# Joining eight pieces of work into one stage of half-tile steps, with the attention sums passed through memory

## The chip, the cores and the metric

One core of one Trainium2 chip runs the whole program. The metric is the device time of one execution in microseconds; three runs of the kernel before are given by their median, and one execution was profiled. The engines are TensorE (PE, whose weight loads are shown as PEld), VectorE (DVE), ScalarE (ACT), GpSimd (POOL) and SyncE (SP). Each runs its own program in order, and they meet at semaphores only.

## What is computed

Two layers work on 2048 tokens of 256 numbers, that is 16 tiles of 128 tokens. Each tile holds two sequences of 64 tokens. Layer 0 is an attention over the channels and a mixture of 32 experts of which each token takes 6. Layer 1 is a linear attention against a context of the same length, gated, and a dense network of 1024 hidden units with 4-bit weights. The part that the change touches is:

```
x  = x + tanh(g_ffn[0]) * (sum over a token's 6 experts of weight * expert(norm(x)) + shared)
n  = layernorm(x)
q  = feature(n @ Wq.T);  gate = sigmoid(n @ Wg.T + bg)         feature(v) = v + 1 if v > 0 else exp(v)
k, v = split(ctx @ Wkv.T);  k = feature(k)                     16 heads of 16
attn = (q @ sum_s k_s v_s) / (q @ sum_s k_s + 1e-6)            per sequence and head
x  = x + tanh(g_xattn[1]) * ((attn * gate) @ Wo.T)
```

## The kernel before

The program is a row of blocks; a block ends when all engines are done with it. Behind `experts`, which leaves one row for each token and expert in `y_dram`, four blocks follow.

**Combination and norm** (`transposed_norm`, L584, called at L1814). POOL gathers six rows for each token of a tile with six indirect DMAs into `yk` (L1230), and DVE adds them to `c.X` with their weights, one after the other (L1239). After four tiles the layer norm of those tiles follows (`norm_parts`, L469): DVE takes the statistics (L193, L196), ACT makes the reciprocal deviation with Ln and Exp (L564, L566) and the normalised tile `xn` (L573; POOL makes every fourth one, L525), PE transposes it (L554), ACT rounds it to `XH` (L578) and DVE takes the rest `XL` (L514). `prepare_weights` stands beside this: PE fills 13 banks of PSUM with the transposed, dequantised weights, and ACT and DVE split them into `WH` and `WL` (L1321, L1337). The order is a list of stages with lags (`staggered`, L65): step s runs each stage's function for the pair that is due.

**Queries and gates** (`queries_and_gates`, L1393). For each of four chunks of 512 tokens PE makes four banks, each from six matmuls of 512 columns (`product`, L615: high by high, high by low, low by high). DVE and ACT turn them into `QF` and `GATE`.

**Linear attention** (`linear_attention`, L1465). Sixteen tiles go through a pipeline of six steps (`pipelined`, L42): ACT rounds the context (L1588) and POOL takes the rest `cl` (L1515), PE makes keys and values (six matmuls), ACT makes `minus`, `vals` and `exp_k` (L1595 to L1600), DVE makes `keys` (L1616), PE makes the sums over each sequence (L1543), DVE masks them by head into `sums` (L1624, L1627), PE multiplies them with the queries (L1555), DVE divides (L1634 to L1638), PE turns the result back (L1565), DVE multiplies with the gate (L1646), ACT and DVE split the product (L1606, L1651), PE multiplies it with Wo, and DVE adds the result to `c.X` (L1656).

**Feed forward** (`feed_forward`, L1662). It starts with a layer norm of its own.

SP loads weights and stores; in the first of these blocks it only loads two small factors.

## Time and profile before

| what | us |
|---|---|
| median of 3 runs (lowest to highest) | 886.87 (886.0 to 887.4) |
| the profiled execution, its time | 885.42 |
| its span, first to last instruction | 883.3 |
| PE busy in the span | 667.7 (76%) |
| DVE busy | 540.0 (61%) |
| ACT busy | 384.8 (44%) |
| POOL busy | 354.6 (40%) |

The mean granted clock of TensorE is 0.864 of full speed. Busy shares are means over stages with different limits, so the table says little by itself; the rows below are taken stage by stage. In the profile a time in brackets is what the engine stood idle before an instruction, with what released it.

### The profile page before, as it was taken

To read this page: it belongs to the slowest core of one execution; us is meant where nothing else is said; L and a number is where in the kernel's file an instruction comes from. 1 tells how busy PE (TensorE), PEld (TensorE's weight loads), DVE (VectorE), ACT (ScalarE), POOL (GpSimd) and SP (SyncE) were. 2 spreads that over 40 slices of the span, in tenths; PEclk is the share of its full clock that TensorE was granted. 3 is DMA by queue.
4 is the path that set the end of the run, shared out by engine and by line. 5 is a ranking of instruction groups with operands and counts; after the bars stand their busy time and mean duration, and the time that the engine had idled before them with its cause. 6 is when DMAs were issued, how large, how long until landed. Compare 5 with 4: busy or idle time off the path is not lost. (4 is left out here: it accounts for less than half of the span.)

```text
span 883.3 us, 15412 instructions
## 1 busy us (share of the span) xinstructions
PE 667.7 (76%) x4249; PEld 472.2 (53%) x4250; DVE 540.0 (61%) x1365; ACT 384.8 (44%) x735; POOL 354.6 (40%) x456
## 2 busy tenths in 40 slices
PE   2799999966777599999999940240549799689997
PEld 1344444424555478888887730120327588467775
DVE  4778999866788755555555443454444377764443
ACT  2699999956245134433443330110123455353231
POOL 4734333005343556666665357777720232010000
PEclk9799999996799689999999975555558999889999
DMA  5323322203970137786667833333310000000001
GB/s 190 92 65 109 97 82 73 61 2 124 246 184 0 42 120 209 208 250 173 169 172 153 138 99 101 101 96 95 95 30 1 0 1 0 1 1 24 21 2 47
DMA packets 85421, 81.13 MB, mean 92 GB/s; under 512 B 30272, under 2 KB 75152, under 8 KB 85376
## 3 DMA queue, kind: packets, MB, share of 16 engines
q1 hardware_dynamic: 73744, 49.21, 18.7%
q0 software_dynamic: 11344, 31.34, 14.9%
q8 instruction: 25, 0.41, 0.2%
q14 instruction: 20, 0.16, 0.1%
q10 hardware_dynamic: 288, 0.00, 0.0%
HBM read 55.48 MB, written 25.03 MB: 91 GB/s over the span
## 5 line engine op out<-in xcount | busy, mean ns | idle before, releaser
L1088 POOL DMA_INDIRECT xg<-xn_dram,token_of x127 | 122.2, 962 | 84.5 <-PE ps L1136 76.9
L390 ACT ACTIVATE probs<-ps 128x1024 f32<-128x1024 f32 x128 | 129.1, 1021 | 9.1 <-PE ps L338 2.3
L1145 PE MATMUL ps<-gate_up_w,xt 128*128 x508 | 108.9, 339 | 11.0 <-issue 7.4
L1230 POOL DMA_INDIRECT yk<-y_dram,slot x96 | 96.8, 1009 | 46.3 <-issue 28.1
L1145 PEld LDWEIGHTS ps<-gate_up_w,xt 128*128 128x128 f32 x508 | 83.6, 198 | 24.8 <-issue 14.6
L1187 DVE COPY xt<-ps 128x256 f32<-128x256 f32 x127 | 53.9, 424 | 68.7 <-PE ps L1136 68.6
L554 PE MATMUL ps<-ident,xattn_xn 128*128 128x128 f32 x32 | 8.7, 428 | 104.0 <-ACT xattn_xn L573 104.0
L352 PE MATMUL ps<-probs,vals 128*32 128x256 f32 x1024 | 81.4, 391 | 0.1
L1239 DVE SCALAR_TENSOR_TENSOR X<-yk,weight_of,X 128x256 f32<-128x256 f32 x96 | 46.6, 485 | 56.6 <-DMA yk<-y_dram,slot 53.8
L338 PE MATMUL ps<-q,k_head 128*128 128x256 f16 x512 | 78.2, 276 | 1.6 <-ACT probs L390 1.6
L1160 PE MATMUL ps<-down_w,ht 96*128 x254 | 77.5, 388 | 0.2 <-ACT y L1177 0.2
L1177 ACT COPY y<-ps 128x256 f32<-128x256 f32 x127 | 47.3, 372 | 55.5 <-PE ps L1160 55.5
L338 PEld LDWEIGHTS ps<-q,k_head 128*128 128x128 f16 x512 | 40.8, 98 | 56.7 <-issue 45.2
L1171 ACT ACTIVATE silu<-ps 128x96 f32<-128x96 f32 x127 | 31.8, 250 | 86.4 <-PE ps L1145 86.4
L554 PEld LDWEIGHTS ps<-ident,xattn_xn 128*128 128x128 f32 x32 | 6.3, 223 | 105.1 <-ACT xattn_xn L573 105.1
L564 ACT ACTIVATE rstd<-stats,eps 128x4 f32<-128x4 f32 x12 | 3.6, 297 | 127.4 <-DVE stats L196 127.4
L1136 PE MATMUL ps<-ident,xg 128*128 128x128 f32 x254 | 50.9, 283 | 8.9 <-DMA xg<-xn_dram,token_of 8.7
L1199 DVE COPY ht<-ps 96x128 f32<-96x128 f32 x127 | 36.5, 287 | 21.0 <-PE ps L1153 15.9
L1757 DVE CAST hh<-hid 128x512 fp32r<-128x512 f32 x32 | 13.9, 435 | 51.6 <-ACT hid L1734 51.6
L1136 PEld LDWEIGHTS ps<-ident,xg 128*128 128x128 f32 x254 | 35.9, 146 | 15.2 <-DMA xg<-xn_dram,token_of 6.8
L1734 ACT ACTIVATE hid<-ps,b_up 128x512 f32<-128x512 f32 x32 | 21.7, 689 | 50.4 <-PE ps L620 50.2
L290 POOL TENSOR_TENSOR split<-xn,inverse 128x256 f16<-128x256 f32 x16 | 15.5, 966 | 69.2 <-ACT inverse L382 59.2
(259 smaller groups left out, 1576.4 us busy)
## 6 DMA issues: line engine op xcount, KB each, us to landing
y_dram<-y SPq DMA_DIRECT2D x127, 128.0 KB
split_dram<-split SPq DMA_DIRECT2D x16, 256.0 KB, 2.1
k<-split_dram SPq DMA_DIRECT2D x64, 64.0 KB, 1.9
q<-split_dram SPq DMA_DIRECT2D x64, 64.0 KB, 2.0
gate_up_w<-L_ffn_wg SPq DMA_DIRECT2D x16, 192.0 KB, 4.5
gate_up_w<-L_ffn_wu SPq DMA_DIRECT2D x16, 192.0 KB, 5.1
down_w<-L_ffn_wd SPq DMA_DIRECT2D x8, 384.0 KB, 5.5
X<-x SPq DMA_DIRECT2D x4, 512.0 KB, 8.3
```

What stands on the lines that cost most here:

```text
L338: mm = nc.tensor.matmul(scores(w % 2)[:, h, k, :], k_head[:, r4, m, j, k * P:(k + 1) * P], q4[:, r4, j, :], start=(k == 0), stop=(k == KT ...
L352: mm = nc.tensor.matmul(mix(r)[32 * j:32 * j + 32, m // 2, :], vals[:, r4, k, m, j, :], probs[:, w - k + j // 2, j % 2, k, :], start=(m % ...
L390: nc.scalar.activation(probs[:, w, :, :, :], scores(w % 2), ACT.Exp, scale=ALPHA).then_inc(exped, 1)
L1088: pool.indirect_dma_start(out=xg[:, b % RING, :], out_offset=None, in_=xn_dram, in_offset=bass.IndirectOffsetOnAxis(ap=plan.token[:, b:b + ...
L1136: mm = nc.tensor.transpose(x_turn(r)[:, k, :], xg[:, r % RING, k * P:(k + 1) * P], c.ident[:, :])
L1145: mm = nc.tensor.matmul(gate_up(r), xt[:, r % RING, k, :], w.gate_up[:, bass.ds(e, 1), k, :].rearrange("p a f -> p (a f)"), start=(k == 0) ...
L1160: nc.tensor.matmul(result(r), ht[:, r % RING, :], w.down[:, bass.ds(e, 1), :].rearrange("p a d -> p (a d)"), start=True, stop=True).then_i ...
L1177: nc.scalar.copy(y[:, r, :], result(r)).then_inc(y_ready, 1)
L1187: nc.vector.tensor_copy(xt[:, r, :, :], x_turn(r)).then_inc(x_lifted, 1)
L1199: nc.vector.tensor_copy(ht[:, r, :], h_turn(r)).then_inc(h_lifted, 1)
L1230: pool.indirect_dma_start(out=yk[:, t % 2, k, :], out_offset=None, in_=y_dram, in_offset=bass.IndirectOffsetOnAxis(ap=plan.slot[:, t, k:k ...
L1239: nc.vector.scalar_tensor_tensor(out=c.X[:, t, :], in0=yk[:, t % 2, k, :], scalar=plan.weight[:, k, t:t + 1], in1=c.X[:, t, :], op0=ALU.mu ...
```

## The change

`transposed_norm`, `combine_parts`, `prepare_weights`, `queries_and_gates` and the first half of `linear_attention` become one block, `combine_and_project`; the rest of `linear_attention` becomes the block `attend`. The masked sums of each tile go to a buffer in device memory, `sums_dram`, in the first block and come back in the second. The engines of the first block follow a timetable of 44 steps; a step has half a tile, three of the 96 gathers. Each function has a step for its n-th piece: the weights at step n // 2, the keys and values of tile u at `kv_at(u)` = 8 + 3 * u // 2 (so 8, 9, 11, 12, 14, ... 30), the statistics of chunk c at 8 c + 7, the norm of pair p at 8 * (p // 2) + 9 + p % 2, and the queries and gates at `out_at(n)` = 12, 14, 20, 22, 28, 30, 36, 38. Within a step an engine runs the functions in the order of its list. The weights' factors are loaded two loads earlier, in `experts`; some tensors move, and `part` of `experts` is single instead of double. `rstd` loads a table of ACT before and another after its two instructions. The whole block is written out without loops.

```diff
+def timetable(steps, stages):
+    for step in range(steps):
+        for n, at, f in stages:
+            for k in range(n):
+                if at(k) == step:
+                    f(k)
...
+def combine_and_project(nc, c, i, w, plan, y_dram, sums_dram):
...
+        kv = lambda u: c.ps[:, 2 + u % 2, :]
+        total = c.ps[:, 4:6, 0:2 * (P + 1)].rearrange("p k (e n) -> p k e n", e=2)
+        q_bank, g_bank = c.ps[:, 6, :], c.ps[:, 7, :]
...
+        HALF = TOP // 2
+        STEPS = 2 * NT + 12
+        fill_at = lambda n: n // 2
+        kv_at = lambda u: 8 + 3 * u // 2
+        later = lambda at, by: lambda k: at(k) + by
+        stats_at = lambda ch: 8 * ch + 7
+        pair_at = lambda p: 8 * (p // 2) + 9 + p % 2
+        out_at = lambda n: 8 * (n // 2) + 12 + 2 * (n % 2)
...
+            def gather(half):
+                t = half // 2
+                for k in range(HALF * (half % 2), HALF * (half % 2 + 1)):
+                    if t >= 2:
+                        pool.wait_ge(mixed, TOP * (t - 2) + k + 1)
+                    pool.indirect_dma_start(out=yk[:, t % 2, k, :], out_offset=None, in_=y_dram,
+                                            in_offset=bass.IndirectOffsetOnAxis(ap=plan.slot[:, t, k:k + 1], axis=0)
+                                            ).then_inc(fetched[half % 4], 16)
+            def context_low(u):
+                pool.wait_ge(ch_ready, u + 1)
+                nc.gpsimd.tensor_tensor(clo[:, u % 2, :, :], c.CT[:, u, :, :], chi[:, u % 2, :, :].bitcast(F32),
+                                        ALU.subtract).then_inc(cl_ready, 1)
...
+            timetable(STEPS, [(NT, later(kv_at, -1), context_low), (2 * NT, lambda h: h, gather), (1, lambda _: 1, set_rows)])
...
+            def keep(u):
+                sp.wait_ge(sums_ready, u + 1)
+                sp.dma_start(sums_dram[u], sums[:, u % 2, :, :, :].rearrange("p k e n -> p (k e n)")).then_inc(kept[u % 2], 16)
...
+            def mix(half):
+                t = half // 2
+                dve.wait_ge(fetched[half % 4], 16 * HALF * (half // 4 + 1))
+                for k in range(HALF * (half % 2), HALF * (half % 2 + 1)):
+                    if k:
+                        dve.wait_ge(mixed, TOP * t + k)
+                    nc.vector.scalar_tensor_tensor(out=c.X[:, t, :], in0=yk[:, t % 2, k, :], scalar=plan.weight[:, k, t:t + 1],
+                                                   in1=c.X[:, t, :], op0=ALU.mult, op1=ALU.add).then_inc(mixed, 1)
+            def stats(ch):
+                dve.wait_ge(mixed, TOP * (4 * ch + 4))
+                layernorm_stats(nc, dve, c, bn, bn_ready, stats_ready, range(4 * ch, 4 * ch + 4))
...
+            def mask_sums(u):
+                dve.wait_ge(summed, u + 1)
+                if u >= 2:
+                    dve.wait_ge(kept[u % 2], 16 * (u // 2))
...
+            def feature(n):
+                dve.wait_ge(q_exp_ready, n + 1)
+                nc.vector.scalar_tensor_tensor(out=c.QF[:, n % 2, 512 * (n // 2):512 * (n // 2) + 512], in0=q_bank, scalar=0.0,
+                                               in1=exp_q[:, n % 2, :], op0=ALU.max, op1=ALU.add).then_inc(q_done, 1)
...
+            timetable(STEPS, [(BANKS, fill_at, weight_low), (NT, later(kv_at, 2), mask_sums), (NT // 2, later(pair_at, 1), norm_low),
+                              (2 * NT, lambda h: h, mix), (CH, later(stats_at, 1), offset), (CH, stats_at, stats),
+                              (NT, later(kv_at, 1), key), (2 * CH, out_at, feature), (2 * CH, out_at, gate)])
...
+            def keys_values(u):
+                pe.wait_ge(cl_ready, u + 1)
+                if u == 0:
+                    pe.wait_ge(wl_ready, BANKS)
+                if u >= 2:
+                    pe.wait_ge(vals_ready, u - 1)
+                    pe.wait_ge(keys_ready, u - 1)
+                for k in range(KT):
+                    mm = product(nc, kv(u), (chi[:, u % 2, k, :], clo[:, u % 2, k, :]), (c.WH[:, 3 + k, :], c.WL[:, 3 + k, :]),
+                                 k == 0, k == KT - 1)
+                mm.then_inc(kv_ready, 1)
...
+            def total_heads(u):
+                pe.wait_ge(keys_ready, u + 1)
+                pe.wait_ge(vals_ready, u + 1)
+                if u >= 1:
+                    pe.wait_ge(sums_ready, u)
...
+            def project(n):
+                cols = slice(512 * (n // 2), 512 * (n // 2) + 512)
+                pe.wait_ge(low_ready, 2 * (n // 2) + 2)
+                for m, out, before, ready in ((0, q_bank, q_done, q_ready), (1, g_bank, tanh_ready, g_ready)):
+                    if n:
+                        pe.wait_ge(before, n)
+                    for k in range(KT):
+                        of = slice(k * D + (n % 2) * P, k * D + (n % 2 + 1) * P)
+                        mm = product(nc, out, (c.WH[:, m, of], c.WL[:, m, of]), (c.XH[:, k, cols], c.XL[:, k, cols]),
+                                     k == 0, k == KT - 1)
+                    mm.then_inc(ready, 1)
...
+            timetable(STEPS, [(BANKS, fill_at, fill), (NT, later(kv_at, 2), total_heads), (2 * CH, out_at, project),
+                              (NT, kv_at, keys_values), (NT // 2, pair_at, turn_norm)])
...
+            def rstd(ch):
+                act.wait_ge(stats_ready, 4 * ch + 4)
+                nc.scalar.preload_act_table_set(EXP_SET)
+                nc.scalar.activation(c.rstd[:, four(ch)], c.stats[:, four(ch), 1], ACT.Ln, bias=c.eps[:, 0:1]).then_inc(log_ready, 1)
+                act.wait_ge(log_ready, ch + 1)
+                nc.scalar.activation(c.rstd[:, four(ch)], c.rstd[:, four(ch)], ACT.Exp, scale=-0.5).then_inc(rstd_ready, 1)
+                nc.scalar.preload_act_table(ACT.Exp)
...
+            def context_high(u):
+                if u >= 2:
+                    act.wait_ge(kv_ready, u - 1)
+                nc.scalar.copy(chi[:, u % 2, :, :], c.CT[:, u, :, :]).then_inc(ch_ready, 1)
+            def key_value(u):
+                act.wait_ge(kv_ready, u + 1)
+                if u >= 2:
+                    act.wait_ge(summed, u - 1)
+                if u == 0:
+                    act.wait_ge(rows_set, 4)
+                nc.scalar.activation(minus[:, u % 2, :], kv(u)[:, 0:D], ACT.Relu, scale=-1.0)
+                for e in range(2):
+                    last = nc.scalar.mul(vals[:, u % 2, :, e, 0:P], halves(kv(u)[:, D:2 * D]), rows[:, e:e + 1])
+                last.then_inc(vals_ready, 1)
+                act.wait_ge(vals_ready, u + 1)
+                nc.scalar.activation(exp_k[:, u % 2, :], minus[:, u % 2, :], ACT.Exp, scale=-1.0).then_inc(exp_ready, 1)
+            def curves(n):
+                act.wait_ge(q_ready, n + 1)
+                if n >= 2:
+                    act.wait_ge(q_exp_ready, n - 1)
+                nc.scalar.activation(below[:, n % 2, :], q_bank, ACT.Relu, scale=-1.0)
+                act.wait_ge(g_ready, n + 1)
+                if n >= 2:
+                    act.wait_ge(gate_done, n - 1)
+                nc.scalar.activation(tanh_g[:, n % 2, :], g_bank, ACT.Tanh, bias=c.half_bg[:, n % 2:n % 2 + 1],
+                                     scale=0.5).then_inc(tanh_ready, 1)
+                act.wait_ge(tanh_ready, n + 1)
+                if n >= 2:
+                    act.wait_ge(q_done, n - 1)
+                nc.scalar.activation(exp_q[:, n % 2, :], below[:, n % 2, :], ACT.Exp, scale=-1.0).then_inc(q_exp_ready, 1)
...
+            timetable(STEPS, [(BANKS, fill_at, weight_high), (CH, later(stats_at, 1), rstd), (NT, later(kv_at, 1), key_value),
+                              (NT, later(kv_at, -2), context_high), (NT // 2, pair_at, normed),
+                              (NT // 2, later(pair_at, 1), norm_high), (2 * CH, out_at, curves)])
...
+def attend(nc, c, sums_dram):
...
+                    sp.wait_ge(quotient_ready, t - RING + 1)
+                sp.dma_start(sums[:, t % RING, :, :, :].rearrange("p k e n -> p (k e n)"), sums_dram[t]).then_inc(sums_in[t % RING], 16)
...
+            staggered([(0, NT, divide), (2, NT, turn_back), (4, NT, project)])
...
+            staggered([(1, NT, quotients), (3, NT, gate), (5, NT, add), (3, NT, low)])
...
+        sums_dram = nc.dram_tensor("sums_dram", (NT, P, KT * 2 * NUM_DEN), F32, kind="Internal").ap()
         y_dram = nc.dram_tensor("y_dram", (BLOCKS * P, D), F32, kind="Internal").ap()
         with ExitStack() as held:
-            plan = plan_tensors(nc, held)
-            layer1 = raw_weights(nc, held, i)
             with ExitStack() as early:
+                plan = plan_tensors(nc, early, held)
+                layer1 = raw_weights(nc, held, i)
                 w = expert_weights(nc, early)
                 route(nc, c, i, w, plan, xn_dram, layer1.lowest)
                 experts(nc, c, w, plan, xn_dram, y_dram, layer1)
             c.WH, c.WL = sb("WH", [P, 13, 512], F32R), sb("WL", [P, 13, 512], F32R)
             c.half_bg, c.b_up, c.gated_b_down = sb("half_bg", [P, KT]), sb("b_up1", [P, HID // P]), sb("gated_b_down", [P, KT])
-            with ExitStack() as early:
-                transposed_norm(nc, c, "xattn1_", prepare_weights(nc, early, c, i, layer1), combine_parts(nc, early, c, plan, y_dram))
-        with ExitStack() as late:
-            c.QF = late.enter_context(nc.sbuf_tensor("QF", [P, KT, TOK], F32))
-            c.GATE = late.enter_context(nc.sbuf_tensor("GATE", [P, KT, TOK], F32))
-            queries_and_gates(nc, c)
-            linear_attention(nc, c)
+            over = lambda name, shape, at: nc.alloc_sbuf_tensor_at(name, shape, F32, offset=layer1.lowest + at)
+            c.QF, c.GATE, c.below = over("QF", [P, KT, TOK], 0), over("GATE", [P, KT, TOK], 16384), over("below", [P, 2, 512], 32768)
+            combine_and_project(nc, c, i, layer1, plan, y_dram, sums_dram)
+            attend(nc, c, sums_dram)
         feed_forward(nc, c, out)
```

## Rows read from the trace of the kernel before

**Rows 1.** Windows, stage by stage: start:end, length, each engine's busy time, clock, DMA.
```profile
514.50:666.60 152.10, 45.39 (x150) 29.16 (x150) 71.76 (x155) 21.89 (x47) 101.76 (x100) 0.52 0.29 84
666.60:692.60 26.00, 23.89 (x96) 19.30 (x96) 13.57 (x24) 11.08 (x17) 0.02 (x1) 0.92 0.00 1
692.60:766.40 73.80, 67.24 (x416) 52.93 (x416) 49.85 (x144) 32.56 (x96) 18.49 (x39) 0.98 0.00 1
```

**Rows 2.** Timeline of POOL in the combination: start, us, engine, line.
```profile
515.20 2.46 POOL L1230 DMA_INDIRECT yk<-y_dram,slot  x1 [15.85 <-POOLq L1062]
...
578.95 1.23 POOL L525 TENSOR_SCALAR xattn_xn<-X,stats,rstd 128x256 f32<-128x256 f32 x1
580.35 1.03 POOL L1230 DMA_INDIRECT yk<-y_dram,slot  x1 [0.17 <-issue]
...
644.08 0.94 POOL L1230 DMA_INDIRECT yk<-y_dram,slot  x1 [0.30 <-issue]
```

**Rows 3.** Groups of instructions: the subtraction that POOL makes in the linear attention.
```profile
L1515 POOL TENSOR_TENSOR cl<-CT,ch 128x256 fp32r<-128x256 f32 x16 | 11.7, 735 | 38.2 <-ACT ch L1588 38.2
```

**Rows 4.** The gathers of L1230, issue to landing.
```profile
DMA to landing us min/median/max: 2.7/2.8/4.2
```

**Rows 5.** Timeline of the combination: one tile mixed, then statistics and deviation.
```profile
549.83 3.09 DVE L1239 SCALAR_TENSOR_TENSOR X<-yk,weight_of,X 128x256 f32<-128x256 f32 x6 [4.67 <-DMA yk<-y_dram,slot]
...
552.95 1.41 DVE L193 BATCH_NORM_STATS2 xattn_bn<-X 128x6 f32<-128x256 f32 x4
...
554.80 0.30 ACT L564 ACTIVATE rstd<-stats,eps 128x4 f32<-128x4 f32 x1 [34.77 <-DVE stats L196]
555.13 0.21 ACT L566 ACTIVATE rstd<-rstd 128x4 f32<-128x4 f32 x1
```

**Rows 6.** Timeline of ACT: a table load and what follows it.
```profile
514.50 1.28 ACT L611 ACT_TABLE_LOAD   x1 [2.25 <-PEq L1062]
515.80 0.20 ACT L1312 ACTIVATE half_bg<-bg 128x2 f32<-128x2 f32 x1
```

**Rows 7.** Timeline of ACT in the linear attention: one tile's keys and values.
```profile
717.31 0.38 ACT L1595 ACTIVATE minus<-ps 128x256 f32<-128x256 f32 x1 [1.91 <-PE ps L620]
...
718.30 0.42 ACT L1600 ACTIVATE exp_k<-minus 128x256 f32<-128x256 f32 x1
...
718.90 0.42 ACT L1588 CAST ch<-CT 128x256 fp32r x1
```

**Rows 8.** Timeline of PE: 512-column matmuls, then a tile's sums and its successor.
```profile
668.73 0.63 PE L619 MATMUL ps<-XL,WH 128*128 128x512 f32 x1
...
669.16 0.63 PE L620 MATMUL ps<-XH,WL 128*128 128x512 f32 x1
...
714.74 1.14 PE L1543 MATMUL ps<-vals,keys 128*128 128x258 f32 x4
...
715.52 0.58 PE L618 MATMUL ps<-WH,ch 128*128 128x512 f32 x1
```

**Rows 9.** Windows in the routing stage (columns as in rows 1).
```profile
258.00:270.00 12.00, 8.72 (x73) 6.62 (x72) 10.07 (x10) 7.54 (x11) 6.61 (x4) 1.00 0.01 2
```

**Rows 10.** Timeline of the feed forward's norm: first deviation, then first low part.
```profile
768.29 0.30 ACT L564 ACTIVATE rstd<-stats,eps 128x4 f32<-128x4 f32 x1 [0.60 <-DVE stats L196]
...
772.30 0.69 DVE L514 TENSOR_TENSOR XL<-ps,XH 128x512 fp32r<-128x512 f32 x1 [0.80 <-ACT XH L578]
```

**Rows 11.** Timeline of ACT in the queries and gates: two gate banks.
```profile
679.65 1.25 ACT L1456 ACTIVATE tanh_g<-ps,half_bg 128x512 f32<-128x512 f32 x2
```

**Rows 12.** Timeline of one of the last tiles of the linear attention.
```profile
758.48 0.17 DVE L1634 TENSOR_SCALAR den<-ps 128x16 f32<-128x16 f32 x1
...
759.32 0.41 DVE L1651 TENSOR_TENSOR gl<-gated,gh 128x256 fp32r<-128x256 f32 x1
...
760.36 0.42 DVE L1646 TENSOR_TENSOR gated<-ps,GATE 128x256 f32<-128x256 f32 x1
...
760.82 0.41 ACT L1606 CAST gh<-gated 128x256 fp32r<-128x256 f32 x1 [2.53 <-DVE gated L1646]
```

**Rows 13.** DMA issues, KB each, us from issue to landing.
```profile
split_dram<-split SPq DMA_DIRECT2D x16, 256.0 KB, 2.1
```

More of the change, by code:

```diff
@@ L499, in stats @@
             if s % 2 == 0:
-                if mixing is not None:
-                    for t in range(2 * s, 2 * s + 4):
-                        mixing.vector(dve, t)
-                    dve.wait_ge(mixing.mixed, TOP * (2 * s + 4))
                 layernorm_stats(nc, dve, c, bn, bn_ready, stats_ready, range(2 * s, 2 * s + 4))
@@ L1474, in linear_attention @@
         sums = sb("sums", [P, 2, KT, 2, NUM_DEN])
-        qs = sb("qs", [P, 2, KT, P])
-        den, inv_den = sb("den", [P, KT, HEADS_HALF]), sb("inv_den", [P, KT, HEADS_HALF])
+        below = c.below
+        fetched = [sem(f"fetched{r}") for r in range(4)]
+        mixed, bn_ready, stats_ready, rstd_ready, shift_ready = (
+            sem("mx_" + n) for n in ("mixed", "bn_ready", "stats_ready", "rstd_ready", "shift_ready"))
+        xn_ready, turned, high_ready, low_ready, log_ready = (
+            sem("mx_" + n) for n in ("xn_ready", "turned", "high_ready", "low_ready", "log_ready"))
@@ new lines, in combine_and_project @@
+        halves = lambda ap: ap.rearrange("p (k n) -> p k n", k=KT)
+        pair = lambda p: slice(2 * p, 2 * p + 2)
+        four = lambda ch: slice(4 * ch, 4 * ch + 4)
+        BANKS, HT = 13, HID // P
+        HALF = TOP // 2
[6 more added lines that the diff above has]
+        out_at = lambda n: 8 * (n // 2) + 12 + 2 * (n % 2)
@@ new lines, in combine_and_project, with _, set_rows @@
+        block = ctx.enter_context(nc.Block())
+        @block.gpsimd
+        def _(pool):
+            def gather(half):
[10 more added lines that the diff above has]
+                                        ALU.subtract).then_inc(cl_ready, 1)
+            def set_rows(_):
+                nc.gpsimd.memset(rows[:, :], 1.0).then_inc(rows_set, 1)
+                pool.wait_ge(rows_set, 1)
+                nc.gpsimd.affine_select(out=rows[:, :], in_=rows[:, :], compare_op=ALU.is_ge, fill=0.0, base=0,
+                                        pattern=[[-SEQ, 2]], channel_multiplier=1).then_inc(rows_set, 1)
+                pool.wait_ge(rows_set, 2)
+                nc.gpsimd.affine_select(out=rows[:, :], in_=rows[:, :], compare_op=ALU.is_ge, fill=0.0, base=SEQ - 1,
+                                        pattern=[[SEQ, 2]], channel_multiplier=-1).then_inc(rows_set, 1)
+                pool.wait_ge(rows_set, 3)
+                for r in range(2):
+                    for e in range(2):
+                        last = nc.gpsimd.tensor_copy(vals[:, r, :, e, P], rows[:, e:e + 1].to_broadcast([P, KT]))
+                last.then_inc(rows_set, 1)
+            timetable(STEPS, [(NT, later(kv_at, -1), context_low), (2 * NT, lambda h: h, gather), (1, lambda _: 1, set_rows)])
@@ L1477, in linear_attention @@
+def attend(nc, c, sums_dram):
+    with ExitStack() as ctx:
+        sb, sem = scope(nc, ctx)
+        RING = 4
+        sums = sb("sums_in", [P, RING, KT, 2, NUM_DEN])
+        den, inv_den = sb("den", [P, 2, KT, HEADS_HALF]), sb("inv_den", [P, 2, KT, HEADS_HALF])
         att, gated = sb("att", [P, 2, D]), sb("gated1", [P, 2, D])
         gh, gl = sb("gh", [P, 2, KT, P], F32R), sb("gl", [P, 2, KT, P], F32R)
-        rows_set, ones_set = sem("la_rows_set"), sem("la_ones_set")
-        ch_ready, cl_ready, kv_ready, minus_ready, exp_ready = (
-            sem("la_" + n) for n in ("ch_ready", "cl_ready", "kv_ready", "minus_ready", "exp_ready"))
@@ L1482, in linear_attention @@
-        keys_ready, vals_ready, summed, sums_ready, q_ready = (
-            sem("la_" + n) for n in ("keys_ready", "vals_ready", "summed", "sums_ready", "q_ready"))
+        sums_in = [sem(f"sums_in{r}") for r in range(RING)]
         quotient_ready, den_ready, inv_ready, att_ready, turned = (
@@ L1580, in _ @@
         @block.scalar
         def _(act):
-            act.wait_ge(rows_set, 3)
-            act.wait_ge(ones_set, 1)
-            def context_high(t, r):
-                if past(t, 2):
-                    act.wait_ge(kv_ready, t - 1)
-                nc.scalar.copy(ch[:, r, :, :], c.CT[:, t, :, :]).then_inc(ch_ready, 1)
-            def key_value(t, r):
-                act.wait_ge(kv_ready, t + 1)
-                if past(t, 2):
-                    act.wait_ge(summed, t - 1)
-                nc.scalar.activation(minus[:, r, :], kv(r)[:, 0:D], ACT.Relu, scale=-1.0).then_inc(minus_ready, 1)
-                for e in range(2):
-                    last = nc.scalar.mul(vals[:, r, :, e, 0:P], halves(kv(r)[:, D:2 * D]), rows[:, e:e + 1])
-                last.then_inc(vals_ready, 1)
-                act.wait_ge(minus_ready, t + 1)
-                nc.scalar.activation(exp_k[:, r, :], minus[:, r, :], ACT.Exp, scale=-1.0).then_inc(exp_ready, 1)
```

531 lines of the change are left out of this document (214 added, 317 removed).

## The prediction

> **What bounds the kernel now.** I first read the windows by stage [rows 1], where the reader is to see three different limits in a row. In the combination (152.1 us) no engine that computes is busy half of the time; POOL is, with 101.8 us, and PE has 45.4 us of work at a clock of 0.52. In the queries and gates (26 us) and in the linear attention (73.8 us) PE is the engine that is always busy, 23.9 and 67.2 us. Then I read the timeline of POOL [rows 2]: the 96 gathers leave from 515.20 to 645.02, 129.8 us, one each 1.26 us (0.95 and a gap of 0.30), and POOL hardly waits. So the combination lasts as long as POOL issues, plus 21.6 us from the last gather to its end, while PE, ACT and DVE have room. The groups, the landing times and a few timelines give the price of each hop [rows 3 to 8, 10 to 12].
>
> **What is removed.** The 26.0 us of the queries and gates and the part of the attention that makes keys, values and sums no longer stand behind the combination. Both need PE only where POOL bounds, so they can be covered; the question is what their chains do to POOL.
>
> **What POOL has to issue.** It loses the normalisation of every fourth tile. Two of the four stand between gathers, and each costs 1.23 + 0.17 of gap in place of a gap of 0.30, so 1.1 us [rows 2]: -2.2 us. It gets 16 subtractions for the context, 0.735 us each [rows 3] with the same exchange of gaps, 0.6 us: +9.7 us. The eight tiny instructions of `set_rows` I price between nothing and two such subtractions, and take 0.6 us. That is 129.8 - 2.2 + 9.7 + 0.6 = 137.9 us if POOL never waits. A step of three gathers is then 3.8 us long, and 4.5 us with a subtraction in it.
>
> **Where POOL waits.** The subtraction for tile u stands on POOL at step `kv_at(u)` - 1, ahead of that step's gathers, so whatever it waits for holds the gathers too. It needs `context_high(u)`, which ACT runs one step earlier, behind the `rstd` and the `key_value(u - 2)` of its own list. A step is no common clock: DVE can begin `mix(s)` only when the last gather of step s has landed, 2.8 us after its issue [rows 4], so 1.8 us after POOL has gone on to step s + 1, and ACT and PE hang on DVE. Prices: half a mix 3.09 / 2 = 1.55; statistics of four tiles 1.85; Ln and Exp 0.55 [rows 5]; a table load 1.28 [rows 6]; `key_value` 1.41, with one hop more 1.5; `context_high` 0.42 [rows 7], and a key like it. On PE a 512-column matmul takes 0.43 us at half clock (at 668.73) [rows 8], so `keys_values` (6) 1.4 to 2.6 and `project` (12) 2.7 to 5.1 us at full and half clock, and the sums 0.78 [rows 8] to 1.56. The granted clock in the combination is 0.52 [rows 1]; PE will have well over twice the work there, and in the routing stage it held 1.00 at 8.7 us busy in 12 [rows 9], so both ends stay open.
>
> - Behind a `rstd`: landing 1.8 + mix 1.55 + statistics 1.85 + two loads with Ln and Exp 3.1 + `key_value` 1.5 + `context_high` 0.4 = 10.2 us. POOL gives it steps 8 and 9 (8.3 us) before step 10: wait 1.9. Before step 17 it gives only step 16 (4.5): 5.7. Before step 25 only step 24 (3.8): 6.4.
> - Behind `project`, at step 22: landing 1.8, mix 1.55, key 0.4, sums 0.8 to 1.6, `project` 2.7 to 5.1, `keys_values` 1.4 to 2.6, `key_value` 1.5, `context_high` 0.4 = 10.6 to 15.0, against steps 20 and 21 (8.3): wait 2.3 to 6.7; I take 4, a little under the middle, as PE is busy there for most of the time. The like chain before step 16 is swallowed by that of step 17.
> - The same without `project`, before steps 13, 19 and 28: 7.9 to 9.9 against 8.3, so 0 to 1.6 each; I take 0.5 each.
> - DVE is in order too: `feature` and `gate` stand in step 14 ahead of the mix of step 15, and `norm_low` in step 18 ahead of its mix: 0 to 2 us each, taken as 1.
>
> That is 1.9 + 5.7 + 6.4 + 4 + 1.5 + 2 = 21.5 us; by the bounds 16 to 30. If all work kept its covers, POOL would wait for nothing; that is a rival below.
>
> The Trainium skill, "ScalarE: Activation LUTs", section "What ACT_TABLE_LOAD costs", says that a switch of table set costs a drain beside the load, about 2.66 us in all, and tells authors to finish one set before the next; this speaks against the eight loads of `rstd`. In the row the load takes 1.28 us and the next activation starts 0.02 us after it, so no drain is seen behind it. By the page's figure, an estimate, each of the three waits behind `rstd` and the tail would grow by 2.8 us, 11 us in all.
>
> **The tail.** The last gather leaves at 515.2 + 137.9 + 21.5 = 674.6. Then landing 1.8, mix 1.55, statistics 1.85, a load 1.28, from Ln to the first pair's low part 4.7 (768.29 to 772.99) [rows 10], the second load 1.28, the second pair 1.7 (an estimate from the ACT work of 1.1 and a 0.6 split in the same stage), `project(6)` 5.1 (PE comes from idling; 2.7 would be the other end), Tanh and Exp 0.63 each [rows 11] and the feature like a low part 0.69, so 2.0 with hops, `project(7)` 2.7, which must wait for bank 6, and its curves 2.0: 26 us. The block ends at about 700.6, the next begins 0.3 later. Before, the gates were done at 692.6 [rows 1]: 8 us later than before.
>
> **The attention that is left.** DVE gets per tile: den to att and into the next instruction 0.84 (758.48 to 759.32) [rows 12], gate to the end of ACT's rounding 0.87 (760.36 to 761.23, in which the add of the previous tile hides), and the low part 0.41: 2.1 us. PE's part, 67.2 / 16 = 4.2 us a tile less 1.4 for keys and values and 0.8 for the sums, is 2.0 at full clock, just below that. 16 x 2.1 = 34; ahead of it the first sums come back from memory (2.1 us for a transfer of 256 KB [rows 13]; these are 272 KB) and the first products at half clock, 4 to 5 us; behind it the last tile's way out, 4 us: 43 us, between 40 and 46. The loads after the first have four buffers, so 8 us, and are hidden; the stores of `sums_dram`, some 4.5 MB over 150 us, are hidden in engines that are at 0.29 now [rows 1]; without that cover each landing would be later by up to 1.4 us, the most that a gather takes now over the median [rows 4].
>
> `part` in one buffer and two more loads in `experts` I cost at nothing: the six rounds are in order on DVE anyway, and the transfers are hidden behind the experts' PE work; uncovered they are below 2 us.
>
> **Sum.** 701 + 43 = 744 against 766.4 [rows 1]: -22.4 us. The profiled execution (885.42, span 883.3) is 1.45 below the median of 886.87; on the median's scale the forecast is 864.5, and by the waits' bounds alone 859 to 873.
>
> **Rivals.** (a) *The hops are hidden, POOL never waits.* For it: every function has a step of its own, and no engine's work in a step is longer than the step. Against: the sums above, for which one step is too short. It gives 864.5 - 21.5 = 843, with 838 to 850 around it. (b) *The table switches cost twice the load.* If ACT stands still once more for 1.28 us at each of the two switches of a `rstd`, the three waits behind it and the tail grow by 2.6 us each, 10 us: 875. The row of the load, with 0.02 us behind it, is against it [rows 6]. This is the case that the skill's page describes. (c) *More hops are late:* PE stays at half clock and the DVE waits in front of the mixes last, so waits of 32 to 40 us: 875 to 883. For it: the clock of 0.52 in the same stage; against: well over twice the PE work there. (d) *Slower than before.* PE runs in order, so `keys_values(u)` stands behind the sums of u - 1; if each of the eight pairs of tiles then makes POOL wait, and not four of them, the covered work is paid again at POOL's place. From 22.4 + 21.5 = 44 us of waits on, 5.5 a pair, it is slower: 890. Nothing in the prices reaches 5.5 without a `project` or a `rstd` in the pair. (e) *The gain and the waits cancel*, within 0.2%, which is about what a measurement of this kernel can tell from no change: waits of 42 to 46 us.
>
> **Chances.** Forecast (859 to 873) 0.47; (a) 0.20; (b) 0.08; (c) 0.16; (d) 0.06; (e) 0.03. So faster 0.91, same 0.03, slower 0.06. The range for 8 in 10 takes most of (a), all of (b) and half of (c): 841 to 878.
>
> **What would show it.** In the profile after, POOL's groups would show gathers and subtractions with idle time released by ACT's rounding of the context, some 20 us, in pieces of 5 to 7 at two of the statistics and 2 to 7 at step 22; from first to last gather some 159 us; from the last gather to the end of the block 26; the attention 43 us with DVE nearly always busy; feed forward as before, 116.9. Wrong would be: no such idle time on POOL (a), gaps beside the table loads (b), PE's clock at 0.5 through the block (c), idle time at every pair (d), or gathers slower than 1.26 us beside the new stores.

## The result and the profile after

The changed kernel takes 877.86 us (median of 4 runs, 874.71 to 880.29) against 887.13 us (4 runs, 886.0 to 888.32) of the kernel before: a ratio of 0.9893, 95% interval 0.9852 to 0.9935. It is faster by 9.3 us, about 1%, where 22.4 were forecast. The profiled execution took 875.75 us, with a span of 874.0 us.

The windows of the changed kernel answer to [rows 1]. The cuts are the first work of the block, the end of POOL's gathers of step 6, the first subtraction, the end of the last gather, the end of the block and the start of the feed forward.

```profile
514.70:545.00 30.30, 27.15 (x90) 17.17 (x90) 17.94 (x27) 8.50 (x16) 23.44 (x28) 0.62 0.30 87
545.00:556.80 11.80, 10.77 (x29) 6.63 (x28) 3.12 (x6) 2.16 (x5) 0.07 (x2) 0.50 0.04 11
556.80:687.70 130.90, 75.94 (x248) 55.28 (x248) 68.77 (x163) 57.80 (x127) 84.00 (x91) 0.76 0.34 104
687.70:715.70 28.00, 15.24 (x40) 10.30 (x40) 9.50 (x26) 10.30 (x17) 0.00 (x0) 0.70 0.07 25
715.70:757.00 41.30, 33.67 (x256) 24.33 (x256) 30.91 (x96) 6.49 (x16) 0.00 (x0) 0.88 0.38 110
757.00:874.00 117.00, 101.83 (x448) 80.64 (x448) 52.79 (x112) 40.35 (x69) 4.89 (x4) 0.94 0.05 18
```

In the second row POOL does next to nothing for 11.8 us while PE is busy for 10.77 of them at a clock of 0.50. The timeline of POOL, which answers to [rows 2], shows where it stands. These are the last gather of step 6, the eight subtractions with a wait of their own (line 1306), and the last gather.

```profile
544.01 1.03 POOL L1300 DMA_INDIRECT yk<-y_dram,slot  x1 [0.30 <-DVE X L1356]
556.78 0.73 POOL L1306 TENSOR_TENSOR cl<-CT,ch 128x256 fp32r<-128x256 f32 x1 [11.73 <-ACT ch L1535]
...
571.48 0.73 POOL L1306 TENSOR_TENSOR cl<-CT,ch 128x256 fp32r<-128x256 f32 x1 [2.17 <-ACT ch L1535]
...
585.67 0.74 POOL L1306 TENSOR_TENSOR cl<-CT,ch 128x256 fp32r<-128x256 f32 x1 [1.60 <-ACT ch L1535]
...
602.57 0.73 POOL L1306 TENSOR_TENSOR cl<-CT,ch 128x256 fp32r<-128x256 f32 x1 [4.29 <-ACT ch L1535]
...
610.53 0.72 POOL L1306 TENSOR_TENSOR cl<-CT,ch 128x256 fp32r<-128x256 f32 x1 [3.61 <-ACT ch L1535]
...
636.57 0.73 POOL L1306 TENSOR_TENSOR cl<-CT,ch 128x256 fp32r<-128x256 f32 x1 [5.15 <-ACT ch L1535]
...
656.35 0.73 POOL L1306 TENSOR_TENSOR cl<-CT,ch 128x256 fp32r<-128x256 f32 x1 [7.13 <-ACT ch L1535]
...
671.17 0.73 POOL L1306 TENSOR_TENSOR cl<-CT,ch 128x256 fp32r<-128x256 f32 x1 [2.35 <-ACT ch L1535]
...
686.60 1.08 POOL L1300 DMA_INDIRECT yk<-y_dram,slot  x1 [0.30 <-DVE X L1356]
```

These are steps 7, 10, 13, 16, 17, 22, 25 and 28, and the waits add up to 38.0 us. The largest is the first, at a step for which the forecast had no wait. The timeline of all engines around it shows what is late:

```profile
551.21 0.58 ACT L1509 CAST WH<-ps 128x512 fp32r<-128x512 f32 x1 [4.01 <-PE ps L1443]
...
555.81 0.58 ACT L1509 CAST WH<-ps 128x512 fp32r<-128x512 f32 x1 [4.01 <-PE ps L1443]
556.29 0.71 ACT L1535 CAST ch<-CT 128x256 fp32r<-128x256 f32 x2
556.42 0.69 DVE L1348 TENSOR_TENSOR WL<-ps,WH 128x512 fp32r<-128x512 f32 x1 [2.48 <-ACT WH L1509]
...
557.57 0.79 PE L586 MATMUL ps<-WH,ch 128*128 128x512 f32 x1 [1.79 <-POOL cl L1306]
```

ACT runs in order, and in step 6 `weight_high(12)` stands ahead of `context_high(0)`. The 13th bank is filled only at 555.8, so the rounding of a tile that has been in SBUF all along waits for it, and POOL and its gathers wait for that rounding.

### The profile page after: what moved, and what is told of

It is laid out like the page before. It is cut to its first block and busy times, and to the rows that moved or that the text cites. A ratio compares the mean times of both kernels' runs of the same rounds, so it can differ in the third digit from the quotient of the medians.

```text
span 874.0 us, 15177 instructions
## 1 busy us (share of the span) xinstructions
PE 689.7 (79%) x4249; PEld 482.1 (55%) x4250; DVE 538.2 (62%) x1357; ACT 404.7 (46%) x754; POOL 337.8 (39%) x436
## 5 line engine op out<-in xcount | busy, mean ns | idle before, releaser
L1113 PE MATMUL ps<-gate_up_w,xt 128*128 x508 | 107.7, 336 | 11.7 <-issue 8.0
L1300 POOL DMA_INDIRECT yk<-y_dram,slot x96 | 94.5, 984 | 41.2 <-issue 20.0
L1139 ACT ACTIVATE silu<-ps 128x96 f32<-128x96 f32 x127 | 31.8, 250 | 85.8 <-PE ps L1113 85.8
L1356 DVE SCALAR_TENSOR_TENSOR X<-yk,weight_of,X 128x256 f32<-128x256 f32 x96 | 49.0, 510 | 35.6 <-DMA yk<-y_dram,slot 33.4
L1476 PE MATMUL ps<-vals,keys 128*128 128x258 f32 x64 | 27.4, 571 | 48.1 <-DVE keys L1377 48.1
L1476 PEld LDWEIGHTS ps<-vals,keys 128*128 128x128 f32 x64 | 15.7, 270 | 56.6 <-DVE keys L1377 54.4
L586 PE MATMUL ps<-XH,WH 128*128 128x512 f32 (+1 forms) x96 | 42.9, 447 | 3.7 <-DVE QF L1392 2.3
L524 POOL TENSOR_SCALAR ffn_xn<-X,stats,rstd 128x256 f32<-128x256 f32 x8 | 9.8, 1220 | 87.8 <-ACT rstd L563 72.5
```

The lines of the kernel that those rows point to most:

```text
L586: nc.tensor.matmul(out, lh, rh, start=first, stop=False)
L1113: mm = nc.tensor.matmul(gate_up(r), xt[:, r % RING, k, :], w.gate_up[:, bass.ds(e, 1), k, :].rearrange("p a f -> p (a f)"), start=(k == 0) ...
L1300: pool.indirect_dma_start(out=yk[:, t % 2, k, :], out_offset=None, in_=y_dram, in_offset=bass.IndirectOffsetOnAxis(ap=plan.slot[:, t, k:k ...
L1356: nc.vector.scalar_tensor_tensor(out=c.X[:, t, :], in0=yk[:, t % 2, k, :], scalar=plan.weight[:, k, t:t + 1], in1=c.X[:, t, :], op0=ALU.mu ...
```

## The experiments

The comparison of two executions needs one caution. The first gather of the 12 experiments left anywhere between 511.9 and 522.0 us, with the same code ahead of it. So the table counts from the first gather; what lies behind the block varies by no more than 2.5 us (157.3 to 159.8). Ratios are to the kernel before, run on the same chip; the other columns are from the profiled execution: the waits above 0.5 us on POOL between its gathers, the time from the start of the first gather to the start of the last, and from there to the end of the block (tail).

| kernel | us | ratio (95%) | waits | gathers | tail |
|---|---|---|---|---|---|
| changed kernel | 877.9 | 0.9893 (0.9852 to 0.9935) | 38.0 | 171.2 | 29.1 |
| e1 first contexts in step 0 | 870.5 | 0.9823 (0.9793 to 0.9852) | 33.4 | 166.7 | 29.2 |
| e2 subtraction on DVE | 856.9 | 0.9666 (0.9622 to 0.9711) | 22.4 | 143.8 | 38.3 |
| e3 four context buffers | 855.4 | 0.9652 (0.9620 to 0.9685) | 9.5 | 143.8 | 35.1 |
| e4 no table loads | 872.9 | 0.9858 (0.9825 to 0.9891) | 32.9 | 166.7 | 28.9 |
| e5 dense load at the banks | 870.7 | 0.9827 (0.9800 to 0.9854) | 33.0 | 167.2 | 27.4 |
| e6 e3 and dense load | 851.7 | 0.9605 (0.9567 to 0.9643) | 6.1 | 140.2 | 35.4 |
| e7 e3, five banks later | 854.4 | 0.9631 (0.9602 to 0.9660) | 12.0 | 146.2 | 35.5 |
| e8 e3, other banks in the tail | 852.1 | 0.9606 (0.9571 to 0.9640) | 13.5 | 147.6 | 31.5 |
| e9 e1 and dense load | 866.9 | 0.9781 (0.9736 to 0.9826) | 27.5 | 161.2 | 29.2 |
| e10 e6 and e8 | 848.4 | 0.9570 (0.9543 to 0.9596) | 5.7 | 140.8 | 31.8 |
| e11 e10, dense load in the tail | 843.1 | 0.9527 (0.9492 to 0.9562) | 1.1 | 136.6 | 29.2 |
| e12 load of the banks' own kind | 869.8 | 0.9810 (0.9786 to 0.9833) | 30.5 | 164.1 | 27.5 |

How far single executions agree is seen in e3 and e8, whose code up to the last gather's step is the same: 143.8 and 147.6 us. Differences of some 4 us in the column of the gathers are therefore no finding by themselves. The ratios are close too: the intervals of e1 and e5 touch that of the changed kernel, and that of e4 overlaps it. Likewise e9 overlaps with e1 and e5, e10 with e6 and e8, and e11 with e10. Where totals don't separate two kernels, the readings below rest on single waits and clocks in the rows.

**e1, the order on ACT.**

```diff
-                              (NT, later(kv_at, -2), context_high), (NT // 2, pair_at, normed),
+                              (NT, lambda u: 0 if u < 2 else kv_at(u) - 2, context_high), (NT // 2, pair_at, normed),
```

> One part of the change undone: ACT rounds the context of the first two tiles in step 0, ahead of the weight banks, and not in steps 6 and 7 behind them. Theory 1: the wait of 11.73 us at the subtraction of step 7 (ACT's rounding stands behind the 11th to 13th bank) was what the forecast left out, and it stands in the sum one for one: the wait is gone, the others stay, and the kernel takes 866 us instead of 878. Theory 2: the banks themselves are late (the last one is split at 557.11), and the keys wait for all of them, so most of it comes back at step 10: from 557.1 half of two mixes, statistics, two loads with Ln and Exp, the first key_value and the rounding end at about 567, against 571.5 now; the wait at step 10 grows from 2.2 to 9 or 10 us and only 4 to 5 us are left: 873 to 874. Theory 3: POOL's waits are not what sets the end; no change, 878.

The first wait is gone, and the one at step 10 has grown from 2.17 to 9.57 us:

```profile
571.31 0.73 POOL L1306 TENSOR_TENSOR cl<-CT,ch 128x256 fp32r<-128x256 f32 x1 [9.57 <-ACT ch L1535]
```

That is the mechanism of theory 2: first to last gather is 4.5 us shorter, not 11.7. The keys wait for all 13 banks, and most of what was taken from the first wait is met again three steps later. The median, 870.5, lies between the two forecasts (866, and 873 to 874).

**e5 and e12, why the banks take 41 us.** Both add matmuls behind each bank, into a bank of PSUM that nobody reads: e5 four of 512 columns, e12 three of the banks' own kind.

```diff
+                for _ in range(4):
+                    nc.tensor.matmul(c.ps[:, 3, :], c.XH[:, 0, 0:P], c.XH[:, 1, 0:512], start=True, stop=True)
```
```diff
+                for _ in range(3):
+                    nc.tensor.matmul(c.ps[:, 3, 0:P], c.CT[:, 0, 0, :], c.ident[:, :], start=True, stop=True)
```

> The changed kernel with four more matmuls of 512 columns behind each of the 13 weight banks; their result goes to a bank that nobody reads, so they are only load for PE. It asks why the banks take 41 us: in the stretch 535 to 556.8 PE was busy for 20.8 of 21.8 us at a granted clock of 0.50. Theory 1 (busy time alone doesn't give the full clock, denser work does): the clock rises to 1.00, 20 us of banks and 52 x 0.23 us of load end some 8 us earlier than now, and POOL's first wait falls from 11.7 to 3 or 4 us. Theory 2 (the clock stays at one half in this stretch whatever PE does): 52 x 0.43 = 22 us more, the first wait is 30 to 34 us, and the kernel takes about 895 us.

> A control for the dense matmuls: on the changed kernel, three more matmuls behind each bank of the kind that the banks consist of themselves (128 columns, 32-bit, against the identity), about as long as two of the 512-column ones at half clock (3 x 0.3 us). Theory 1 (the added 512-column matmuls raised the clock by their kind, not by more of the same): the clock stays at 0.50 from 525 on, the banks take 13 x 0.9 = 11 to 12 us longer, POOL's first wait is 22 to 24 us, and the kernel takes 885 to 889 us. Theory 2 (any more work behind a bank, in place of a pause in which PE changes from one bank to the next, raises it): as with the dense ones, clock 1.00 and 871 us.

PE in windows of 5 us (length, busy, instructions, granted clock, DMA share, GB/s), first of the changed kernel:

```profile
520.00:525.00 5.00, 2.76 (x14) 1.00 0.35 98
525.00:530.00 5.00, 4.72 (x11) 0.52 0.29 89
535.00:540.00 5.00, 5.00 (x16) 0.50 0.37 106
...
550.00:555.00 5.00, 5.00 (x15) 0.50 0.00 0
```

The same of e5:

```profile
525.00:530.00 5.00, 5.00 (x24) 1.00 0.28 80
535.00:540.00 5.00, 5.00 (x27) 1.00 0.36 105
```

And of e12:

```profile
525.00:530.00 5.00, 4.55 (x24) 1.00 0.30 80
535.00:540.00 5.00, 5.00 (x32) 1.00 0.37 105
```

In the changed kernel PE stood still for 2.52 us ahead of the matmul at 525.28, waiting for DVE to empty a bank; from there on the clock is 0.50 for 30 us, with PE busy without a gap:

```profile
521.61 1.16 PE L1434 MATMUL ps<-ident,up_q 128*128 128x128 f32 x8
525.28 2.07 PE L1431 MATMUL ps<-up_b,up_at 16*128 16x512 f32 x2 [2.52 <-DVE WL L1348]
```

With more work behind each bank the clock stays at 1.00. In e5 the last bank is split 35.6 us after the first gather (551.83 less 516.22) instead of 41.7, and the first wait is 5.29 us; in e12 it is 2.95. So theory 1 of e5 holds for the clock, and theory 1 of e12 falls: the kind of the added matmul is not what did it, since more of the same kind did it too. With the load PE still stood still at this place, for 0.45 us in e12, 1.31 in e6 and 1.56 in e10, and the clock stayed at 1.00, so a pause by itself doesn't bring it down. Whether the shorter pause is the reason, or something else in the denser sequence, was not separated.

**e9, both halves together.** The edits are those of e1 and of e5, with two matmuls instead of four.

> Both halves of the first wait on the changed kernel, with two context buffers as it has: the first two contexts rounded in step 0, and two dense matmuls of 512 columns behind each bank as load for PE. Theory 1 (the 11.7 us have two causes in a row, ACT's order and banks at half clock, and each alone gives back some 5 us only because the other still stands): the first wait is gone, the one at step 10 stays at about 2 us (statistics at 555, tables 558, key_value 559.5, rounding 560, against POOL at 557.5 counted from a first gather at 515.4), POOL waits some 26 us in all, first to last gather 160 us, 866 us. Theory 2 (the two are one cause, undone once): as with either alone, 870 to 871.

Theory 1, nearly to the microsecond: no wait at step 7, 2.18 us at step 10, waits of 27.5 us, 161.2 us of gathers, 866.9 us. In one profiled execution each, e1 shortens the gathers by 4.5, e5 by 4.0 and both by 10.0 us. What decides, as the totals overlap, is the wait that is left: 9.57 us at step 10 in e1, 5.29 at step 7 in e5, and only the 2.18 at step 10 in e9. These are two causes in a row, of which either alone leaves the other standing.

**e2 and e3, no gather behind a chain.** e2 moves `context_low` from POOL to the end of the same step on DVE:

```diff
-            timetable(STEPS, [(NT, later(kv_at, -1), context_low), (2 * NT, lambda h: h, gather), (1, lambda _: 1, set_rows)])
+            timetable(STEPS, [(2 * NT, lambda h: h, gather), (1, lambda _: 1, set_rows)])
...
-                              (NT, later(kv_at, 1), key), (2 * CH, out_at, feature), (2 * CH, out_at, gate)])
+                              (NT, later(kv_at, 1), key), (2 * CH, out_at, feature), (2 * CH, out_at, gate),
+                              (NT, later(kv_at, -1), context_low)])
```

e3 leaves it on POOL and gives the context four buffers, so that ACT rounds the first four tiles in step 0 and each later one two steps earlier; it holds e1's edit in it:

```diff
-        chi, clo = sb("ch", [P, 2, KT, P], F32R), sb("cl", [P, 2, KT, P], F32R)
+        chi, clo = sb("ch", [P, 4, KT, P], F32R), sb("cl", [P, 4, KT, P], F32R)
...
-                              (NT, later(kv_at, -2), context_high), (NT // 2, pair_at, normed),
+                              (NT, lambda u: 0 if u < 4 else kv_at(u) - 4, context_high), (NT // 2, pair_at, normed),
```

> One part of the change done elsewhere: the subtraction that makes cl is moved from POOL to DVE, at the end of the same step, so no gather stands behind the chain of the keys. Theory 1: the gathers were held by these waits (38 us) and by 16 x 0.6 us of issue, and nothing else has become a bound: last gather some 48 us earlier, 830 us. Theory 2: the chain itself (banks at half clock, statistics, tables, project) is the bound, DVE stands in it as POOL did and the gathers wait for the mix of two tiles before: the waits move from POOL's subtraction to POOL's gathers and to DVE, and 10 to 25 us are gained: 853 to 868. Theory 3: DVE, with 16 x 0.41 us more and every mix behind the subtraction, is worse as the place: 878 or more.

> The chain's distance alone: four buffers instead of two for ch and cl, the first four contexts rounded in step 0 and each later one two steps earlier than now, so that the subtraction on POOL finds it three steps old. Nothing else moves. Theory 1: the 38 us of POOL's waits come from ACT's one step of lead only; all but 0 to 8 us of them go: 840 to 848 us, with the POOL gathers at a steady 1.26 us. Theory 2: the chains behind (keys, sums, project on PE, statistics and tables on ACT) need the time whatever POOL does; the waits come back as gathers that wait for a mix, 860 to 870. Theory 3: only the first wait goes, 866.

In e2 the waits move as theory 2 said: 13 gathers wait for DVE's mix, 22.4 us in all, as the one at 624.99:

```profile
624.99 1.07 POOL L1300 DMA_INDIRECT yk<-y_dram,slot  x1 [2.59 <-DVE X L1351]
```

e3 lies between its theories. The waits are down to 9.5 us, near theory 1, but the tail has grown from 29.1 to 35.1 us: the keys, sums and projects are now behind the gathers, and DVE and PE have them to do after the last gather. 27.4 us less of gathers became 21.4 us less of block.

**e4, the table loads.**

```diff
-                nc.scalar.preload_act_table_set(EXP_SET)
-                nc.scalar.activation(c.rstd[:, four(ch)], c.stats[:, four(ch), 1], ACT.Ln, bias=c.eps[:, 0:1]).then_inc(log_ready, 1)
+                nc.scalar.activation(c.rstd[:, four(ch)], c.stats[:, four(ch), 1], ACT.Identity, bias=c.eps[:, 0:1]).then_inc(log_ready, 1)
...
-                nc.scalar.preload_act_table(ACT.Exp)
```

> The two table loads of each rstd are left out; for this the logarithm is replaced by a plain addition of the epsilon, so the reciprocal deviation is not computed (its place, its two instructions and all waits stay). Theory 1: a load costs its 1.28 us and nothing beside it; of the waits behind rstd up to 2.2, 2.6 and 2.6 us go at steps 10, 17 and 25, and 1.3 in the tail: 8 to 9 us, 869 to 870. Theory 2 (a switch costs twice its load): 14 to 18 us, 860 to 864. Theory 3: the loads are hidden behind other work, within 2 us of 878.

The block is 4.7 us shorter from the first gather (195.6 against 200.3), the median 872.9: less than theory 1, which had 8 to 9, and far from theory 2. The waits behind `rstd` themselves went about as theory 1 had them: the one at step 10 is gone (2.17 before), step 17 has 0.91 left of 3.61 and step 25 has 3.83 of 7.13, 8.2 us in all. But steps 13, 16, 19, 22 and 28 together wait 3.0 us more, and the tail is only 0.2 shorter, as ACT now waits there 2.83 us for `mx_shift`, the offset of the norm, which DVE makes. The rows are the subtractions of steps 17, 22 and 25 and that wait in the tail:

```profile
603.39 0.73 POOL L1306 TENSOR_TENSOR cl<-CT,ch 128x256 fp32r<-128x256 f32 x1 [0.91 <-ACT ch L1533]
...
631.36 0.73 POOL L1306 TENSOR_TENSOR cl<-CT,ch 128x256 fp32r<-128x256 f32 x1 [6.14 <-ACT ch L1533]
...
647.86 0.73 POOL L1306 TENSOR_TENSOR cl<-CT,ch 128x256 fp32r<-128x256 f32 x1 [3.83 <-ACT ch L1533]
...
688.35 2.08 ACT L1523 ACTIVATE mx_xn<-X,mx_shift,rstd 128x256 f32<-128x256 f32 x4 [2.83 <-DVE mx_shift L1365]
```

So the loads stood in the chain at those three places, and a part of their price came back at the waits of other steps.

**e6, e7, e8, on the kernel of e3.** e6 adds two dense matmuls behind each bank as in e9. e7 fills the last five banks in steps 6 to 11 in two banks of PSUM and lets the keys wait for five banks. e8 changes the last project's banks. Lines of e7, then of e8, each with the places that follow from them left out:

```diff
-        fill_at = lambda n: n // 2
+        fill_at = lambda n: n // 2 if n < 8 else n - 2 + n // 10
...
-                    pe.wait_ge(wl_ready, BANKS)
+                    pe.wait_ge(wl_ready, 5)
...
```
```diff
-        q_bank, g_bank = c.ps[:, 6, :], c.ps[:, 7, :]
+        q_bank = lambda n: c.ps[:, 2 if n == 7 else 6, :]
+        g_bank = lambda n: c.ps[:, 3 if n == 7 else 7, :]
...
```

> The kernel with four context buffers and two such extra matmuls behind each bank. Theory 1: clock 1.00, banks at 541 instead of 556 counted from a first gather at 515; what was left of POOL's waits (9.5 us) and the 6 us by which its tail had grown go for the most part: 841 to 848 us. Theory 2: clock 0.50, 11 us more of work on PE, the keys start 11 us later and the chains lag more: 860 to 866.

> The kernel with four context buffers, and the last five banks, which only the feed forward needs, made in steps 6, 7, 9, 10 and 11 in two banks of PSUM, so that the keys wait for the first five banks only. Theory 1: the late start of the first keys (562 counted from a first gather at 520) is carried through the block; it comes 10 us earlier, and the rest of the waits and the longer tail shrink: 845 to 849 us. Theory 2: it is PE's amount of work at half clock before step 12 that is late, and its order doesn't matter: 853 to 857.

> The kernel with four context buffers, and the last queries and gates (n = 7) go to the banks 2 and 3 that the keys have left, so that they don't wait for DVE to free bank 6. Theory 1: the gap of 2.25 to 3.3 us ahead of the last project goes, and nothing else: 852 to 853 us. Theory 2: PE, without the pause, comes to the full clock within the last project: 849 to 851. Theory 3: the way of ACT's and DVE's last curves is as long either way, no change: 855.

e6 (851.7) hits neither range; its waits fell to 6.1 us, but its tail stayed at 35.4, which theory 1 had not expected. e7's time is that of theory 2: its first keys did start earlier, 30.4 us after the first gather against 42.0 in e3, but neither waits nor gathers got shorter, and its interval overlaps that of e3. e8's tail is 3.6 us shorter (31.5 against 35.1); the intervals of e8 and e3 overlap a little, so the total by itself would not show it. The median is that of theory 1, but the rows of the last project (length, busy, instructions, clock), first of e3 and then of e8, show what theory 2 named:

```profile
691.98:696.54 4.56, 4.56 (x12) 0.63 0.00 0
```
```profile
695.70:698.71 3.01, 3.00 (x13) 0.97 0.00 0
```

Without the pause of 2.25 us ahead of it the project runs at nearly full clock and takes some 1.5 us less as well.

**e10 and e11, the version that beats both.** e10 joins e3, e6 and e8. e11 adds dense matmuls into bank 3 in the tail: six behind the last sums, four behind the last turned tiles.

```diff
+                if u == NT - 1:
+                    dense(6)
...
+                if p == NT // 2 - 1:
+                    dense(4)
...
```

> The three edits that gained, together: four context buffers, two dense matmuls behind each bank, the last project in the banks of the keys. Theory 1: they stand in different places (POOL's waits, the banks, the tail) and add: 851.7 less 3 to 4 us, 848. Theory 2: the tail's gain was from the same lag of the chains that the dense matmuls remove: 851 to 852.

> The same, with six dense matmuls of 512 columns behind the last sums and four behind the last turned tiles, at places where PE waits for ACT and DVE. In the tail both projects ran at half clock (5.3 and 4.6 to 5 us against 2.7). Theory 1: the load brings PE to the full clock before the first of them: 4 to 5 us less, 843 to 844. Theory 2: the clock stays at one half, and the load is hidden or delays the projects by up to 1.5 us: 848 to 850.

e10 is at the time of theory 1; its tail is 3.6 us shorter than that of e6. In e11 the clock is that of theory 1. The two last projects (length, busy, instructions, clock) ran in the changed kernel as

```profile
701.07:706.41 5.34, 5.33 (x12) 0.53 0.00 0
708.66:713.24 4.58, 4.58 (x12) 0.63 0.00 0
```

and in e11 as

```profile
672.89:675.75 2.86, 2.86 (x13) 1.00 0.00 0
675.75:678.50 2.75, 2.75 (x13) 1.00 0.00 0
```

The tail of e11 is 2.6 us shorter than that of e10, less than the 4 to 5 of theory 1: in e10 only the first of the two projects was still at half clock (5.20 us at 0.50), the second already ran at 0.95. Another 4 us between the blocks of these two executions lie among the gathers, where their code is the same, and are no finding. e11 takes 843.1 us, 4.7% less than the kernel before and, by the two ratios, 3.7% less than the changed one.

## Why the prediction was wrong, step by step

Forecast and measurement are compared in the profiled executions, where the span was to be 883.3 - 22.4 = 860.9 and was 874.0: 13.1 us more.

**POOL's issue.** Forecast 137.9, measured 134.2: -3.7. The forecast counted to the end of the last gather, as the 129.8 us of before do (515.20 to 645.02); counted so, the gathers took 172.3 us here (515.41 to 687.68), and 38.0 of them were waits. A subtraction did cost 0.6 (1.87 from gather to gather with one in between, at 560.18 and 562.05, against 1.26). But the 129.8 us [rows 2] were taken over whole, and a part of them was not issue at the steady pace: before there were two waits for a mix (0.81 and 1.54 us, where a gap is 0.30) and a gather of 1.1 to 1.2 us every few.

**Where POOL waits: the step that failed.** Forecast 21.5 (16 to 30), measured 38.0: +16.5. Of the waits that were named, step 10 was 2.2 against 1.9, steps 16 and 17 together 7.9 against 6.7 (5.7, and 1 for DVE's order ahead of the mix of step 15), step 22 5.2 against 4, step 25 7.1 against 6.4; steps 13 and 28 were 1.6 and 2.4 against 0.5 each, step 19 and the mix of step 18 nothing against 0.5 and 1. Together 26.3, inside the bounds of 16 to 30. One of them is in the wrong place: the chain before step 16, which the forecast let that of step 17 swallow, made POOL wait 4.29 us itself. The other 11.7 us are the wait at step 7. What failed is the list itself. It began at step 10 and looked for what stands ahead of `context_high(u)` among `rstd` and `key_value(u - 2)`; for u = 0 there is neither, and the 13 banks stand there instead, which took PE 41 us, most of it at half clock. The forecast had no term for these banks at all, neither for their place on ACT's queue nor for the keys that wait for them, which e1 brings out at step 10. e9 takes both away, and comes near the forecast: 866.9 us against 864.5, and 162.4 us from the first gather to the end of the last against 159.4. Two errors of opposite sign help it there: 27.5 us of waits against 21.5, and 3.0 us less of issue.

**The tail.** Forecast 26, measured 28.0 from the end of the last gather (687.68): +2.0. 1.9 of it is the second project, costed at 2.7 us at full clock; it took 4.58 at 0.63, behind a pause of 2.25 us in which PE waited for DVE to free bank 6. In e8, which takes the pause away, it ran at 0.97 in 3.0 us. The first project and the curves behind each of the two were 0.2 to 0.5 longer each, and what stands ahead of the first was 0.8 shorter. The rows ahead of the second one:

```profile
707.83 0.69 DVE L1392 SCALAR_TENSOR_TENSOR QF<-ps,exp_q 128x512 f32<-128x512 f32 x1 [6.81 <-ACT exp_q L1564]
...
708.66 0.47 PE L586 MATMUL ps<-XH,WH 128*128 128x512 f32 x1 [2.25 <-DVE QF L1392]
```

**The attention that is left.** Forecast 43.3 with the boundary, measured 41.3: -2.0. DVE sets its pace as forecast, 2.06 us a tile:

```profile
748.55 0.17 DVE L1639 TENSOR_SCALAR den<-ps 128x16 f32<-128x16 f32 x1
...
750.61 0.17 DVE L1639 TENSOR_SCALAR den<-ps 128x16 f32<-128x16 f32 x1
```

**Feed forward** 117.0 against 116.9, and the block began 0.2 later. -3.7 + 16.5 + 2.0 - 2.0 + 0.1 + 0.2 = 13.1.

**The rivals.** (a), no waits, did not come; (d) and (e) neither: at steps 13, 19 and 28, which have no `rstd` in their chain, POOL stood for 0 to 2.4 us and not for 5.5. (b): the row of the load answers to [rows 6], and again nothing is seen behind it:

```profile
693.06 1.28 ACT L1513 ACT_TABLE_LOAD   x1 [5.19 <-DVE stats L199]
694.35 0.30 ACT L1514 ACTIVATE rstd<-stats,eps 128x4 f32<-128x4 f32 x1
```

The logarithm starts 0.01 us after the load's 1.28. The Trainium skill, "ScalarE: Activation LUTs", section "What ACT_TABLE_LOAD costs", names a drain of about 1.38 us beside the load; here the trace shows none. In e4, without both loads of a `rstd` (2.56 us), the waits at steps 17 and 25 fell by 2.70 and 3.30 us, by the loads and little more. (c) named the time (875 to 883) and the sum of the waits (32 to 40), but not the place. Its clock of one half held in the banks, where it had its share in the first wait; behind them the mean was 0.76, and no gather was held up by a mix (0.30 us of gap with and without one). So the time came out in its range by a mechanism that it did not name.

## What to carry to other kernels

Where an engine in order is to hand over a piece early, list everything that stands ahead of it on the queue of its producer for the first piece too: start-up work is no part of the steady state that a timetable is drawn for. When a wait is taken away and only a part comes back, look for the wait that has grown behind it; two causes in a row each look half as large as they are together. More buffers, which move the producer ahead (e3), gave as much as moving the consumer to another engine (e2; their intervals overlap for the most part) and more than mending the order alone (e1).

## What the runs showed of the hardware

PE can be busy without a gap for 30 us and stay at a clock of 0.50: the 5-us windows of the changed kernel say 5.00 of 5.00 busy from 530 to 555, with matmuls of 16 rows and 128-column ones against the identity, behind a pause of 2.52 us. With more matmuls of either kind behind each bank the same work ran at 1.00 (e5, e12). Why is not settled by these runs. The Trainium skill, "TensorE: Matmul & The Clock Gate", section "What's actually happening", says that the throttled clock is the default and that activity releases it; in this stretch PE was busy by the profile and the clock did not rise, and the measurement decides. With 52 matmuls added that nobody needs (e5), PE was done with the banks 6.1 us sooner.
